# One mixing step, a bias product, a residual product and half of a weight split moved in an eight-core attention and mixture-of-experts block

## The chip, the cores and the metric

The kernel runs on the eight cores of one Trainium2 chip. Every core runs the same program on its own 256 of the 2048 tokens; nothing is exchanged between cores. The metric is the time on the device of the slowest core, in microseconds (us). Each core has TensorE (matrix products into PSUM), VectorE, ScalarE, GpSimd and SyncE, which work from their own queues in order and wait for each other through semaphores.

## What is computed

Four blocks with residuals, on x of 4 x 512 x 128, with a context of 4 x 32 x 128:

```
x = x + attention(layernorm(x), ctx)                  # 16 heads of 8, 32 keys
x = x + ffn0(layernorm(x))                            # 8 experts of 128x128, top 2, gates from a softmax, bias be
x = x + memory(ctx, layernorm(x))                     # shifts the tokens, appends a strided convolution of the first of them
x = x + ffn1(layernorm(x))                            # 8 experts, silu(x w1) * (x w3) by w2, H = 176, top 2
```

The gates of ffn0 weigh the experts' outputs and their biases: out = sum over e of gate_e * (x We_e + be_e). In ffn1 all eight experts are computed for all tokens and their hidden values are weighed by the gates, zero for those not picked.

## The kernel before

**Tiles.** A core's 256 tokens are two tiles of 128 rows, HEAD and TAIL. Everything before ffn1 runs by tile in the order `ORDER` = (TAIL, HEAD). The memory step needs the tail's normalised rows first, since the convolution reads them and its result lands in the head.

**Split operands.** Wide products use operands split into a high part (fp32r, by a copy) and a low part (the rest, by a subtraction), in three passes: `three_passes`, L696, L697 and L700. The low parts of the weights are made on GpSimd by `low_part` (L308), in two pieces of 768 and 640 columns for w1 and w3; the high parts of w1, w2 and w3 on ScalarE (L352). Products of single fp32 operands are two instructions each on TensorE.

**ffn0.** `experts` computes, per tile, the outputs of the eight experts in two halves of four. VectorE weighs and sums experts 0 to 3: `mix(t, e)`, L617, one step per expert and tile, running sum `mixed`. ScalarE weighs experts 4 to 7 (L405, `weighted`), and TensorE sums those and the bias product in PSUM: L840, four products with the identity, then L842, the transposed gates `gate0T` by `be_pad`. The bias product waits for ScalarE's copy of the gates (L411), which stands behind the tail's four scalings. VectorE then adds both sums: `second_input(t)`, L623, gives x2 and waits for `mix_psum`.

**Normalisations.** `deviation(k, ..)` on VectorE is `moments` (L452), `variance` (L456) and `offset` (L464); GpSimd raises to the power -0.5 (L304); VectorE's `normalise` (L472) applies it. k = 2 belongs to the memory step and k = 3 to ffn1. For k = 3 `centre` (L460) subtracts the mean while GpSimd works, and L656 multiplies by the factor. GpSimd's queue around it: subtraction of w1, `deviation(1)`, wait for the gates of ffn0 (`weight_ready`), subtraction of w3 in both pieces, `deviation(2)`, `deviation(3)` (each TAIL, then HEAD), wait for the gates of ffn1, subtraction of w2, then `hidden_lo` (L346) of seven chunks.

**TensorE behind ffn0.** `keep_clock` (L706) issues products of zeros whose result nobody reads. Then come the constant parts of the memory step (L847, L848), x2 of TAIL (L853), the transposed tail rows for the convolution (L857), the tail's shift (L858), x2 of HEAD (L853), the four products of the convolution (L862), the head's shift (L864), transposes of the centred and the normalised rows (L869, L803), the router's product (L883) and `residual(HEAD)` (L873), which puts x3 into the output's PSUM bank.

**ffn1.** `first(c)` makes the products with w1 and w3 for eleven chunks c of 128 hidden columns; `silu` on ScalarE and `gate_in` and `weigh` on VectorE turn them into `hidden`; ScalarE makes its high part (L427), GpSimd its low part (L346), and VectorE the last low part (L688). `second(c)` adds the products with w2. ScalarE copies the result to `yT` (L434), and one DMA stores it. `first(0)` waits for the high halves of both transposed tiles (`xT_hi`, ScalarE, L357).

**Early lines.** `V_aug` gets a column of masks by a VectorE copy (L565), while GpSimd zeroes `convZ` (L330).

Of the kernel before, what the change touches and what calls it, by code (L numbers as in the profile page):

```python
# [14 lines left out]
def block_program(nc, x_rows, qk_pack, bias_rows, vo_pack, ffn0_pack, be, conv_pack, ctx_rows, w13_pack, w2_pack, out):  # L15
# [3 lines left out]
    ACT = mybir.ActivationFunctionType  # L19
# [7 lines left out]
    D = 128  # L27
    TILES = x_rows.shape[1] // D
    S = TILES * P
# [7 lines left out]
    E = be.shape[0]  # L37
# [12 lines left out]
    HEAD, TAIL = 0, 1  # L50
# [9 lines left out]
    PIECES = (slice(0, P * ((NCH + 1) // 2)), slice(P * ((NCH + 1) // 2), EH))  # L60

    DVE_E = E // 2
# [16 lines left out]
    with es:  # L79
# [15 lines left out]
        ident = diagonals[:, P - CTX:2 * P - CTX]  # L95
# [22 lines left out]
        be_pad = sb("be_pad", [P, D])  # L118
        conv_w = sb("conv_w", [P, CONV, D])
        ctx_pad = sb("ctx_pad", [P, D])  # L120
        w13_in = sb("w13_in", [P, 2, EH])
# [5 lines left out]
        w3_p = [sb(f"w3_{s}", [P, EH], f32r) for s in ("hi", "lo")]  # L127
# [26 lines left out]
        x1, x2, x3 = [sb(f"x{k}", [P, TILES, D]) for k in (1, 2, 3)]  # L154
# [18 lines left out]
        gate0T = sb("gate0T", [P, S])  # L173
        weighted = sb("weighted", [P, TILES, E // 2, D])
# [11 lines left out]
        bank = [pair[i - i % 2][:, i % 2, :] for i in range(6)]  # L186
# [63 lines left out]
        def turn(t):  # L250

            return ORDER.index(t) + 1

        def cols(t):
            return slice(P * t, P * t + P)
# [34 lines left out]
        @block.gpsimd  # L290
        def _(pool):
            own = [0]

            def link(ins):

                own[0] += 1
                ins.then_inc(pool_step, 1)
                pool.wait_ge(pool_step, own[0])

            def deviation(k):  # L300

                for n, at in enumerate([slice(t, t + 1) for t in ORDER] if k in BY_TILE else [slice(0, TILES)]):
                    pool.wait_ge(var_ready[k], n + 1)
                    pool.tensor_tensor(rstd[:, k, at], var_eps[:, k, at], minus_half[:, at], ALU.pow).then_inc(rstd_ready[k], 1)  # L304

            def low_part(part, whole, at, high_ready, low_ready, n=1):
                pool.wait_ge(high_ready, n)
                pool.tensor_tensor(part[lo][:, at], whole[:, at], part[hi][:, at].bitcast(f32), ALU.subtract  # L308
                                   ).then_inc(low_ready, 1)

            pool.memset(minus_half[:, :], -0.5)
            link(pool.memset(diagonals[:, :], 0.0))
            pool.affine_select(out=diagonals[:, :], in_=diagonals[:, :], compare_op=ALU.not_equal, fill=1.0, base=P - CTX,
                               pattern=[[-1, 2 * P]], channel_multiplier=1).then_inc(ident_ready, 1)
            pool.memset(ones[:, :], 1.0).then_inc(ones_ready, 1)
            pool.memset(be_pad[:, :], 0.0).then_inc(pads_zeroed, 1)
            pool.memset(ctx_pad[:, :], 0.0).then_inc(pads_zeroed, 1)
            deviation(0)

            pool.wait_ge(masks_ready, 1)  # L320
            pool.wait_ge(xn_ready[0], TILES)
            for part, ready in ((hi, KT_hi), (lo, KT_lo)):
                pool.wait_ge(ready, 1)
                pool.tensor_tensor(K_all[part][:, :, :],
                                   KT_p[part][:, :].bitcast(f32).unsqueeze(1).broadcast_to([P, H, NKEY]),
                                   head_mask[:, :].unsqueeze(2).broadcast_to([P, H, NKEY]), ALU.mult
                                   ).then_inc(K_all_ready, 1)
            link(pool.memset(place_conv[:, :], 0.0))
            pool.memset(place_conv[0:1, P - COMP:P], 1.0).then_inc(places_ready, 1)
            pool.memset(convZ[:, :, :], 0.0).then_inc(convZ_zeroed, 1)  # L330
            for n, at in enumerate(PIECES0):
                low_part(ffn0_p, ffn0_in, at, ffn0_hi, ffn0_lo, n + 1)
            for n, at in enumerate(PIECES):
                low_part(w1_p, w13_in[:, 0, :], at, w1_hi, w1_lo, n + 1)
            deviation(1)
            pool.wait_ge(weight_ready, 1)
            for n, at in enumerate(PIECES):
                low_part(w3_p, w13_in[:, 1, :], at, w3_hi, w3_lo, n + 1)
            deviation(2)
            deviation(3)  # L340
            pool.wait_ge(gate_ready[1], 1)
            for n, at in enumerate(PIECES2):
                low_part(w2_p, w2_in, at, w2_hi, w2_lo, n + 1)
            for c in range(SPLITS - LAST):
                pool.wait_ge(hidden_hi, c // 2 + 1)
                pool.tensor_tensor(hidden_p[lo][:, c, :], hidden[:, c, :],  # L346
                                   hidden_p[hi][:, c, :].bitcast(f32), ALU.subtract).then_inc(hidden_lo, 1)

        @block.scalar
        def _(act):  # L350
# [51 lines left out]
            for t in ORDER:  # L402
                act.wait_ge(expert_psum, 2 * turn(t))
                for e in range(DVE_E, E):
                    act.activation(weighted[:, t, e - DVE_E, :], ps_experts[t][1][:, D * (e - E // 2):D * (e - E // 2) + D],  # L405
                                   ACT.Copy, scale=weight[:, t, e:e + 1]).then_inc(weighted_ready, 1)
                if turn(t) == 1:

                    act.wait_ge(gateT_zeroed, 1)
                    act.wait_ge(gateT_psum, 1)  # L410
                    act.activation(gate0T[0:E, :], ps_gate0T[0:E, 0:S], ACT.Copy).then_inc(gateT_ready, 1)  # L411
            act.wait_ge(convZ_psum, 1)
            act.wait_ge(convZ_zeroed, 1)
            act.activation(convZ[:, :, P - COMP:P], ps_convZ[:, 0:CTX].rearrange("p (c j) -> p j c", j=CONV), ACT.Copy
# [22 lines left out]
        def _(dve):  # L437
# [28 lines left out]
            def deviation(k, v, t):  # L466
                after(variance(k, t, moments(k, v, t)))
                offset(k, slice(t, t + 1))
# [142 lines left out]
            def mix(t, e):  # L611
                if e == 0:
                    dve.wait_ge(expert_psum, 2 * turn(t) - 1)
                else:
                    after(summed[t])
                before = mixed if e else x1
                summed[t] = step(dve.scalar_tensor_tensor(mixed[:, t, :], ps_experts[t][0][:, D * e:D * e + D],  # L617
                                                          weight[:, t, e:e + 1], before[:, t, :], ALU.mult, ALU.add))
# [5 lines left out]

            for e in range(DVE_E):
                for t in ORDER:
                    mix(t, e)

            second_input(TAIL)
            dve.wait_ge(x2_ready, 1)  # L630
            deviation(2, x2[:, TAIL, :], TAIL)
            second_input(HEAD)
            dve.wait_ge(x2_ready, TILES)

# [57 lines left out]
        def _(pe):  # L692
# [9 lines left out]
            def keep_clock(free_bank, n):  # L702


                for _ in range(n):
                    pe.matmul(free_bank[:, 0:S], idle_operand[:, 0:P], idle_operand[:, :], start=True, stop=True)  # L706
# [130 lines left out]
            for t in ORDER:  # L837
                for e in range(DVE_E, E):
                    pe.wait_ge(weighted_ready, (E - DVE_E) * (turn(t) - 1) + e - DVE_E + 1)
                    pe.matmul(ps_mix[t][:, 0:D], ident, weighted[:, t, e - DVE_E, :], start=(e == DVE_E), stop=False)  # L840
                pe.wait_ge(gateT_ready, 1)
                pe.matmul(ps_mix[t][:, 0:D], gate0T[:, cols(t)], be_pad[:, :], start=False, stop=True).then_inc(mix_psum, 1)  # L842

            keep_clock(bank[3], 5)
            pe.wait_ge(places_ready, 1)
            pe.wait_ge(ld_ctx, 16)
            pe.matmul(ps_moved[TAIL][:, 0:D], place_ctx, ctx_pad[:, :], start=True, stop=False)  # L847
# [23 lines left out]
            def residual(t):  # L871
                pe.wait_ge(x3_ready, turn(t))
                pe.matmul(ps_y[:, cols(t)], x3[:, t, :], ident, start=(turn(t) == 1), stop=False)  # L873
# [9 lines left out]
                last = pe.matmul(ps_logits[1][:, E * t:E * t + E], xc1T[:, cols(t)], ffn0_in[:, XW + E:XW + 2 * E],  # L883
                                 start=(turn(t) == 1), stop=(turn(t) == TILES))
            last.then_inc(logit_psum[1], 1)
            residual(HEAD)

            def first(c):
                if c == 2 * RING.index(4):
                    pe.wait_ge(below_ready[1], 1)  # L890
                if c >= 2 * len(RING):
                    pe.wait_ge(gated_ready, (c - 2 * len(RING)) // 2 + 1)
                for which, (part, low) in enumerate(((w1_p, w1_lo), (w3_p, w3_lo))):
                    for n, p in enumerate(PIECES):
                        if p.start == P * c:
                            pe.wait_ge(low, n + 1)
                    last = three_passes(h_bank(c, which), [w[:, P * c:P * c + P] for w in part], [a[:, :] for a in xT_p[1]],
                                        low_ready=xT_lo[1] if c + which == 0 else None)
                last.then_inc(h_psum, 1)
# [25 lines left out]
            pe.wait_ge(xT_hi[1], TILES)  # L925
            for c in range(NCH):
                first(c)
                if c == GATE_AT:
                    spread_gates()
            for c in SECOND:  # L930
# [62 lines left out]
```

## Time and profile before

| | |
|---|---|
| Time, median of 3 runs | 47.49 us (47.11 to 48.17) |
| The profiled execution's own time | 47.12 us |
| Its slowest core, core 7: span, mean granted clock | 45.3 us, 0.998 |
| The other cores' spans | 43.2 to 44.6 us |
| Busy share of the span (core 7): TensorE, VectorE, ScalarE, GpSimd | 87%, 64%, 47%, 55% |
| Chain that ended last: TensorE, GpSimd, DMA, VectorE, ScalarE | 59%, 12%, 8%, 6%, 5% |

The profile is of one execution on the slowest core; its times count from the span's start. A row gives the start, the duration, the engine (PE is TensorE, DVE is VectorE, ACT is ScalarE, POOL is GpSimd), the line, the operation, what it writes and reads, its shape and how many operations the row holds. The end of a matmul is modelled, and on TensorE the starts are overlapped: the distance from one start to the next is what an operation costs.

### The profile page before, as it was taken

The numbers are of one execution on the slowest core, as the hardware profiler recorded it, in microseconds if no ns is written. First come the engines' busy times: TensorE is split into PE (matmuls) and PEld (weight loads), VectorE is DVE, ScalarE is ACT, GpSimd is POOL, SyncE is SP. The second block draws the span as 40 slices with busy tenths as digits, with TensorE's granted clock in tenths as the row PEclk, the third lists the DMA queues.
The fourth block names the chain that finished last, engine by engine and source line by source line (L and its number), as shares of the span: only waits on it lengthen the run. The fifth ranks groups of instructions, "written<-read, shape, count | busy, mean of one in ns | idle before, by whom it ended". The sixth has DMA issues, their size and how long they took to land.

```text
span 45.3 us, 807 instructions; the slowest of 8 cores (43.2 to 45.3 us)
## 1 busy us (share of the span) xinstructions
PE 39.4 (87%) x263; PEld 35.5 (78%) x263; DVE 29.0 (64%) x118; ACT 21.3 (47%) x56; POOL 25.0 (55%) x37
## 2 busy tenths in 40 slices
PE   0592999999899998999999999799999999999700
PEld 0590959988799995886999898599999999978300
DVE  2827340789205478899998598789197989991000
ACT  3940224400599496744960100428975798700200
POOL 4705449902995999204999324300794499990000
PEclk9999999999999999999999999999999999999999
DMA  0391989999998200000000000000000000000012
GB/s 0 107 205 26 260 220 323 302 248 293 333 353 305 77 5 0 14 0 7 0 0 0 0 0 0 0 7 0 0 0 14 0 0 0 0 0 0 0 42 74
DMA packets 1350, 3.64 MB, mean 80 GB/s; under 512 B 169, under 2 KB 706, under 8 KB 1346
## 3 DMA queue, kind: packets, MB, share of 16 engines
q1 hardware_dynamic: 1346, 3.59, 28.0%
q8 instruction: 2, 0.03, 0.3%
q14 instruction: 2, 0.02, 0.1%
HBM read 3.46 MB, written 0.13 MB: 79 GB/s over the span
## 4 chain that ended last, share of the span: by engine, by line
PE 59%; POOL 12%; DMA 8%; DVE 6%; ACT 5%; issue 3%; SPq 1%; POOLq 0%; ACTq 0%
POOL hidden_lo L346 10%; DMA qk_in<-qk_pack 8%; PE banks L700 4%; PE banks L696 4%; PE banks L697 4%; PE banks L840 4%; PE banks L763 4%; PE bank L696 4%; PE banks L706 4%; PE bank L911 3%; PE bank L697 3%; PE bank L700 3%; PE bank L721 3%; POOL rstd L304 2%; PE banks L731 2%
## 5 line engine op out<-in xcount | busy, mean ns | idle before, releaser
L308 POOL TENSOR_TENSOR w_lo<-w_in,w_hi 128x768 fp32r<-128x768 f32 (+2 forms) x6 | 9.2, 1560 | 6.4 <-DVE gate_wide L529 3.2
L696 PE MATMUL banks<-x1T_hi,w_hi 128*128 128x256 f32 x22 | 6.4, 289 | 0.0
L304 POOL TENSOR_TENSOR rstd<-var_eps,minus_half 128x1 f32<-128x1 f32 (+1 forms) x7 | 4.0, 573 | 4.1 <-DVE var_eps L464 4.0
L700 PE MATMUL banks<-x1T_lo,w_hi 128*128 128x256 f32 x22 | 6.2, 282 | 0.0
L697 PE MATMUL banks<-x1T_hi,w_lo 128*128 128x256 f32 x22 | 6.2, 281 | 0.0
L346 POOL TENSOR_TENSOR hidden_lo<-hidden,hidden_hi 128x256 fp32r<-128x256 f32 x7 | 5.0, 740 | 1.2 <-ACT hidden_hi L427 1.2
L706 PE MATMUL banks<-idle_operand 128*128 128x256 f32 x17 | 4.1, 399 | 1.6 <-DVE idle_operand L536 1.6
L664 DVE TENSOR_TENSOR gated<-banks,silu_h 128x512 f32<-128x512 f32 (+1 forms) x6 | 3.8, 641 | 1.5 <-ACT silu_h L423 1.3
L706 PEld LDWEIGHTS banks<-idle_operand 128*128 128x128 f32 x17 | 3.4, 287 | 1.6 <-DVE idle_operand L536 1.6
L423 ACT ACTIVATE silu_h<-banks 128x256 f32<-128x256 f32 x11 | 3.9, 381 | 1.3 <-PE banks L700 1.3
L352 ACT ACTIVATE w_hi<-w_in 128x768 fp32r<-128x768 f32 (+2 forms) x6 | 4.2, 731 | 0.0
L696 PEld LDWEIGHTS banks<-x1T_hi,w_hi 128*128 128x128 f32 x22 | 4.1, 189 | 0.0
L697 PEld LDWEIGHTS banks<-x1T_hi,w_lo 128*128 128x128 f32 x22 | 4.1, 189 | 0.0
L700 PEld LDWEIGHTS banks<-x1T_lo,w_hi 128*128 128x128 f32 x22 | 4.1, 188 | 0.0
L671 DVE TENSOR_TENSOR hidden<-bank,gated 128x512 f32<-128x512 f32 (+1 forms) x6 | 3.8, 640 | 0.1
L308 POOL TENSOR_TENSOR ffn_lo<-ffn_in,ffn_hi 128x512 fp32r<-128x512 f32 (+1 forms) x2 | 2.7, 1352 | 2.0 <-DVE ffn_hi L578 2.0
L696 PE MATMUL bank<-hidden_hi,w_hi 128*128 128x256 f32 x8 | 2.7, 332 | 0.1
L427 ACT ACTIVATE hidden_hi<-hidden 128x512 fp32r<-128x512 f32 x4 | 2.5, 628 | 0.0
L700 PE MATMUL bank<-hidden_lo,w_hi 128*128 128x256 f32 x8 | 2.2, 280 | 0.0
L697 PE MATMUL bank<-hidden_hi,w_lo 128*128 128x256 f32 x8 | 2.2, 279 | 0.0
L840 PE MATMUL banks<-weighted,diagonals 128*128 128x128 f32 x16 | 2.1, 275 | 0.0
L452 DVE BATCH_NORM_STATS2 bn<-banks 128x6 f32<-128x128 f32 x4 | 1.2, 293 | 1.5 <-PE banks L793 0.9
(182 smaller groups left out, 104.8 us busy)
## 6 DMA issues: line engine op xcount, KB each, us to landing
w_in<-w_pack SPq DMA_DIRECT2D x3, 704.0 KB, 10.6
ffn_in<-ffn_pack SPq DMA_DIRECT2D x1, 520.0 KB, 5.9
conv_w<-conv_pack SPq DMA_DIRECT2D x1, 256.0 KB, 11.5
vo_in<-vo_pack SPq DMA_DIRECT2D x1, 192.0 KB, 3.9
qk_in<-qk_pack SPq DMA_DIRECT2D x1, 160.0 KB, 3.4
x<-x_rows SPq DMA_DIRECT2D x1, 128.0 KB, 2.3
out<-yT SPq DMA_DIRECT2D x1, 128.0 KB, 1.8
rows<-bias_rows SPq DMA_DIRECT2D x1, 1.5 KB
```

The costliest lines, as they stand in the source:

```text
L304: pool.tensor_tensor(rstd[:, k, at], var_eps[:, k, at], minus_half[:, at], ALU.pow).then_inc(rstd_ready[k], 1)
L308: pool.tensor_tensor(part[lo][:, at], whole[:, at], part[hi][:, at].bitcast(f32), ALU.subtract).then_inc(low_ready, 1)
L346: pool.tensor_tensor(hidden_p[lo][:, c, :], hidden[:, c, :], hidden_p[hi][:, c, :].bitcast(f32), ALU.subtract).then_inc(hidden_lo, 1)
L352: act.activation(part[hi][:, at], whole[:, at], ACT.Copy).then_inc(ready, 1)
L423: act.activation(silu_h[:, c, :], h_bank(c, 0), ACT.Silu).then_inc(silu_ready, 1)
L664: dve.tensor_tensor(gated[:, PAIRS[n], :], h_banks(PAIRS[n], 1), silu_h[:, PAIRS[n], :], ALU.mult).then_inc(gated_ready, 1)
L671: dve.tensor_tensor(hidden[:, PAIRS[n], :], ps_gate[:, 0:S].unsqueeze(1).broadcast_to([P, width, S]), gated[:, PAIRS[n], :], ALU.mult).the ...
L696: pe.matmul(o, lhs[hi], rhs[hi], start=start, stop=False)
L697: pe.matmul(o, lhs[lo], rhs[hi], start=False, stop=False)
L700: return pe.matmul(o, lhs[hi], rhs[lo], start=False, stop=stop)
L706: pe.matmul(free_bank[:, 0:S], idle_operand[:, 0:P], idle_operand[:, :], start=True, stop=True)
L840: pe.matmul(ps_mix[t][:, 0:D], ident, weighted[:, t, e - DVE_E, :], start=(e == DVE_E), stop=False)
```

## The change

On VectorE the last mixing step of HEAD (expert 3) moves from ahead of the tail's sum to behind the tail's moments, ahead of its variance. On TensorE the bias product moves from the end of each tile's sum to behind its first product, and ScalarE's copy of the gates moves from behind the tail's fourth scaling to behind its first. The first `keep_clock` behind the sums issues three products instead of five. `residual(HEAD)` moves from ahead of `first(0)` to behind it. On GpSimd the second piece of w3 moves behind both normalisations' powers.

```diff
@@ gpsimd @@
             pool.wait_ge(weight_ready, 1)
-            for n, at in enumerate(PIECES):
-                low_part(w3_p, w13_in[:, 1, :], at, w3_hi, w3_lo, n + 1)
+            low_part(w3_p, w13_in[:, 1, :], PIECES[0], w3_hi, w3_lo, 1)
             deviation(2)
             deviation(3)
+            low_part(w3_p, w13_in[:, 1, :], PIECES[1], w3_hi, w3_lo, 2)
             pool.wait_ge(gate_ready[1], 1)
@@ scalar @@
-                if turn(t) == 1:
-
-                    act.wait_ge(gateT_zeroed, 1)
-                    act.wait_ge(gateT_psum, 1)
-                    act.activation(gate0T[0:E, :], ps_gate0T[0:E, 0:S], ACT.Copy).then_inc(gateT_ready, 1)
+                    if turn(t) == 1 and e == DVE_E:
+
+                        act.wait_ge(gateT_zeroed, 1)
+                        act.wait_ge(gateT_psum, 1)
+                        act.activation(gate0T[0:E, :], ps_gate0T[0:E, 0:S], ACT.Copy).then_inc(gateT_ready, 1)
@@ vector @@
             for e in range(DVE_E):
                 for t in ORDER:
-                    mix(t, e)
+                    if (t, e) != (HEAD, DVE_E - 1):
+                        mix(t, e)
 
             second_input(TAIL)
             dve.wait_ge(x2_ready, 1)
-            deviation(2, x2[:, TAIL, :], TAIL)
+            n = moments(2, x2[:, TAIL, :], TAIL)
+            mix(HEAD, DVE_E - 1)
+            after(variance(2, TAIL, n))
+            offset(2, slice(TAIL, TAIL + 1))
             second_input(HEAD)
@@ tensor @@
-                    pe.matmul(ps_mix[t][:, 0:D], ident, weighted[:, t, e - DVE_E, :], start=(e == DVE_E), stop=False)
-                pe.wait_ge(gateT_ready, 1)
-                pe.matmul(ps_mix[t][:, 0:D], gate0T[:, cols(t)], be_pad[:, :], start=False, stop=True).then_inc(mix_psum, 1)
-
-            keep_clock(bank[3], 5)
+                    last = pe.matmul(ps_mix[t][:, 0:D], ident, weighted[:, t, e - DVE_E, :], start=(e == DVE_E), stop=(e == E - 1))
+                    if e == DVE_E:
+                        pe.wait_ge(gateT_ready, 1)
+                        pe.matmul(ps_mix[t][:, 0:D], gate0T[:, cols(t)], be_pad[:, :], start=False, stop=False)
+                last.then_inc(mix_psum, 1)
+
+            keep_clock(bank[3], 3)
...
             last.then_inc(logit_psum[1], 1)
-            residual(HEAD)
...
             for c in range(NCH):
                 first(c)
+                if c == 0:
+                    residual(HEAD)
                 if c == GATE_AT:
                     spread_gates()
```

## Rows read from the trace of the kernel before

**Rows 1.** Chain of waits, core 7: start, us, what; the part behind TensorE.

```profile
34.74 0.38 ACT silu_h L423
...
37.19 2.88 POOL hidden_lo L346 x4
```

**Rows 2.** Timeline of TensorE, core 7: start, us, engine, line, operation.

```profile
22.73 0.39 PE L842 MATMUL banks<-be_pad,gate0T 128*128 128x128 f32 x2
...
23.99 0.84 PE L706 MATMUL banks<-idle_operand 128*128 128x256 f32 x5
...
25.43 0.23 PE L857 MATMUL banks<-diagonals,xn 16*128 16x16 f32 x1
...
29.74 0.47 PE L873 MATMUL bank<-diagonals,x 128*128 128x128 f32 x2
29.96 0.37 PE L696 MATMUL banks<-x1T_hi,w_hi 128*128 128x256 f32 x1
30.17 0.28 PE L697 MATMUL banks<-x1T_hi,w_lo 128*128 128x256 f32 x1
```

**Rows 3.** Timeline of VectorE, core 7, around the sums and the last normalisation.

```profile
22.83 0.34 DVE L617 SCALAR_TENSOR_TENSOR mixed<-banks,weight,mixed 128x128 f32<-128x128 f32 x1
23.23 0.29 DVE L623 TENSOR_TENSOR x<-banks,mixed 128x128 f32<-128x128 f32 x1
23.55 0.29 DVE L452 BATCH_NORM_STATS2 bn<-x 128x6 f32<-128x128 f32 x1
23.88 0.18 DVE L456 BATCH_NORM_AGGREGATE mean_var<-bn 128x2 f32<-128x6 f32 x1
24.10 0.15 DVE L464 TENSOR_SCALAR var_eps<-mean_var 128x1 f32<-128x1 f32 x1
24.34 0.29 DVE L623 TENSOR_TENSOR x<-banks,mixed 128x128 f32<-128x128 f32 x1
...
24.95 0.34 DVE L472 TENSOR_SCALAR xn<-x,mean_var,rstd 128x128 f32<-128x128 f32 x1
...
28.34 0.28 DVE L656 TENSOR_SCALAR xn<-xc,rstd 128x128 f32<-128x128 f32 x1
28.82 0.29 DVE L656 TENSOR_SCALAR xn<-xc,rstd 128x128 f32<-128x128 f32 x1 [0.21 <-POOL rstd L304]
```

**Rows 4.** Timeline of GpSimd, core 7: w3, then the powers of k = 2 and 3.

```profile
21.06 3.35 POOL L308 TENSOR_TENSOR w_lo<-w_in,w_hi 128x768 fp32r<-128x768 f32 x2 [2.65 <-DVE weight L526]
24.36 0.56 POOL L304 TENSOR_TENSOR rstd<-var_eps,minus_half 128x1 f32<-128x1 f32 x1
...
28.24 0.55 POOL L304 TENSOR_TENSOR rstd<-var_eps,minus_half 128x1 f32<-128x1 f32 x1 [0.68 <-DVE var_eps L464]
```

**Rows 5.** Timeline of ScalarE, core 7: scalings, copy of the gates, transposes' high halves.

```profile
21.01 1.14 ACT L405 ACTIVATE weighted<-bank,weight 128x128 f32<-128x128 f32 x4 [0.60 <-DVE weight L526]
22.02 0.36 ACT L411 ACTIVATE gate0T<-banks 8x256 f32<-8x256 f32 x1
...
29.12 0.69 ACT L357 ACTIVATE x1T_hi<-banks 128x128 fp32r<-128x128 f32 x2
```

**Rows 6.** Groups by line and shape, core 7: count, busy us, mean ns of one.

```profile
L308 POOL TENSOR_TENSOR w_lo<-w_in,w_hi 128x640 fp32r<-128x640 f32 x2 | 3.1, 1560 | 0.0
L460 DVE TENSOR_SCALAR xc<-banks,mean_var 128x128 f32<-128x128 f32 x4 | 1.4, 342 | 0.0
L656 DVE TENSOR_SCALAR xn<-xc,rstd 128x128 f32<-128x128 f32 x2 | 0.6, 280 | 0.2 <-POOL rstd L304 0.2
```

**Rows 7.** Timelines of GpSimd and VectorE: core 5 (7.7 us), core 7 (8.6 us).

```profile
7.71 0.52 POOL L330 MEMSET convZ<- 128x512 f32 x1
7.71 0.56 DVE L565 COPY V_aug<-key_head_mask 128x16 f32<-128x16 f32 x1
...
8.55 0.53 POOL L330 MEMSET convZ<- 128x512 f32 x1
8.79 0.33 DVE L565 COPY V_aug<-key_head_mask 128x16 f32<-128x16 f32 x1
```

## What I expect of the change, and why

> **What bounds the kernel now.** I read the span and clock of each core first, then the chain of waits, then each engine's timeline of core 7, the slowest (span 45.3 us, clock 0.998). That profiled execution took 47.12 us, so 1.8 us lie around the span. From the first expert product at 29.96 to the end of c = 4 in `second`, TensorE has no idle time: all of it is work, and what starts late ends late. The chain leaves TensorE only at `silu` of c = 5 (34.74), goes through ScalarE's `hidden_hi` (L427) to GpSimd's `hidden_lo`, the last four of which end at 40.07, and comes back [rows 1]. Both branches hang on the same thing, TensorE's products from c = 1 to c = 5. So whatever moves these moves the end one for one. They themselves hang on the last normalised tile: pow of HEAD 28.24 to 28.80 on GpSimd [rows 4], `xn` of HEAD at 28.82 on VectorE [rows 3], then transpose, copy, first product. The change works ahead of that point and on both sides of it.
>
> **Part 1, the tail tile's sum earlier.** The tail's sum L623 starts at 23.23, and the change takes one mixing step L617 (22.83 in before) from ahead of it. With that step gone VectorE would be free about 0.26 us earlier, but the sum also waits for TensorE: the bias product L842, last of the tail's five pairs of matmuls, starts at 22.73 and ends at 23.12 [rows 2, 3]. L623 follows by 0.11. That VectorE was not what held it I take from L656 at 28.34: it too has two satisfied waits ahead of it, and it starts before the operation ahead of it has ended, while L623 starts 0.06 after the mixing step's end (22.83 + 0.34) [rows 3]. Moving the bias product inside the sum reorders the same five pairs; their last still ends at 23.12 if ScalarE keeps up. ScalarE's scalings are 0.26 us apart from 21.01; its copy of the gates (0.36 us) now stands after the first and waits for its transposes until about 21.35, so the tail's last scaling ends near 22.5, and its matmul starts no sooner than 22.73 [rows 2, 5]. This edit is hidden by 0.2 us; were that gone, it would cost the excess alone. So the tail's sum stays at 23.23: gain nothing (bound from the other side, if VectorE was the holder: 0.26 earlier).
>
> The removed step comes back between the tail's moments (23.55) and its variance. It starts about 0.22 after the moments and holds the queue for 0.26, where the variance otherwise started at 23.88; the offset thus goes from 24.10 to 24.25, its end to 24.40. In before, pow of TAIL at 24.36 had two releasers at once, that offset and the end of the w3 subtraction (21.06 + 3.35 = 24.41) [rows 3, 4]. With half of the w3 work taken away GpSimd is free near 22.9, so it waits for the offset: pow at 24.50, end 25.05, tail's `xn` at 25.07 instead of 24.95, that is +0.12. The head's sum (24.34) waits for TensorE and does not move.
>
> TensorE was the holder of the next step in before: the transpose L857 starts at 25.43, though `xn` of TAIL is done at 25.29, and by the usual 0.05 it could have started at 25.34. Two fewer clock-keeping matmuls (five take 0.84 in the row, 0.12 apart) put TensorE's queue 0.24 earlier, at 25.19 [rows 2, 3]. Now `xn` decides: 25.41 + 0.05 = 25.46. Part 1 and the shorter keeping together are therefore **+0.03 us** (bounds: -0.20 if the tail's sum comes 0.26 earlier after all, +0.12 if the transpose followed `xn` by 0.14 as the row reads).
>
> **Part 2, residual(HEAD) behind first(0).** Its two matmuls L873 start at 29.74, and first(0) follows at 29.96: 0.22 us. They cost less than that, since the first product needs the high half of the head's transpose, which ScalarE ends at 29.12 + 0.69 = 29.81 [rows 2, 5]. Without the residual there the product starts at 29.86, so 0.12 us of TensorE stand empty. Behind first(0) the residual still takes 0.22, and after such fp32 matmuls the next pair of fp32r starts is 0.21 apart (29.96 to 30.17) instead of 0.12: +0.09. From c = 1 on: **+0.21 us**. What c = 0 gains (0.10) is not passed on, since the chain leaves TensorE at c = 5 [rows 1] and that lies behind the residual either way. Bounds: 0 if the hole does not open, 0.3 if the switch is paid twice.
>
> **Part 3, half of w3 behind all normalisations.** The subtraction of 640 columns takes 1.56 us [rows 6]. It issues no DMA. It moves past four pow operations; behind it waits the w2 subtraction, which begins only when the gates are ready, over 3 us after the pow. So GpSimd's own queue has room. But its start is now the end of the pow of HEAD, just where VectorE's `xn` of HEAD is released. Back-to-back GpSimd operations start up to 0.05 before the one ahead has ended in the rows (24.36 against 24.41) [rows 4]; `xn` starts 0.02 after it [rows 3, 4]. GpSimd is first by some 0.06.
>
> What two such operations do to each other stands early in the trace. On core 5 VectorE's copy L565, of 16 elements in SBUF, and GpSimd's memset L330 both start at 7.71: the copy takes 0.56 and ends 0.04 after the memset. On core 7 the copy starts 0.24 later, takes 0.33, and ends again 0.04 after it [rows 7]. So the copy stood still until GpSimd was through, and at equal starts GpSimd won. The Trainium skill, "SBUF — State Buffer", section "Who interferes with whom", gives this as an exclusive lock on a port pair, held for the whole instruction, against VectorE operations in a two-port mode or with two SBUF inputs; for the copy the trace agrees (0.56 and 0.33 us).
>
> Is `xn` (L656) such an operation? It takes 280 ns, where the same tensor_scalar out of PSUM (L460) takes 342 [rows 6]. Same operation, same 128 columns, 62 ns less: I take it to stream its elements two at a time, the missing 62 ns being the half it saves, and the other half, some 62 ns, what it still streams. By the Trainium skill, "VectorE: DVE Perf Modes", section "Mode 2×_2P — use both read ports for one tensor", an fp32 tensor_scalar from SBUF to SBUF does so; the trace agrees, by the 280 ns. One row speaks against: `xn` of TAIL at 28.34 lies inside the pow of HEAD (28.24 to 28.80) and takes its usual 0.28. I read that as pow, one element per partition, not holding the ports while it computes. By the skill's whole-instruction rule alone that `xn` should have ended after 28.80, and the trace does not show it.
>
> Price if it collides: the subtraction runs 28.78 to 30.34 (with the 0.03), `xn` of HEAD then needs the copy's 0.04 and its own 0.06 of streaming: end 30.44 instead of 29.14 (28.82 + 0.29 + 0.03). That is **+1.30 us**, with nothing beside it: transpose, copy and first product all wait. Bounds: 0 if VectorE gets in first (GpSimd then starts its reads up to 0.2 late, which nobody waits for), 1.45 if the copy's 0.04 and the full 0.28 both follow.
>
> **Sum.** 45.3 + 0.03 + 0.21 + 1.30 = 46.84 us of span, + 1.8 = 48.66. The median of before (47.49) is 0.37 above its profiled execution, the lowest run equals it; I take 0.15 on top: **48.8 us**, forecast: slower.
>
> **The rivals.**
> - *No collision (not slower).* VectorE's `xn` of HEAD takes the ports first, or does not need them. For it: the pow row above, and a lead of only 0.06 us; it decides once GpSimd's first read comes later than that of `xn`. Against: the tie on core 5. Time: 47.12 + 0.24 = 47.36, with the runs' spread 47.1 to 47.7. Chance 0.33.
> - *Part 1 gains.* The tail's sum does start 0.26 earlier, TensorE's 0.24 is used, and no collision: 47.12 - 0.20 + 0.21 = 47.1; with collision 48.4. Chance 0.07 in all, mostly beside the first rival; over 2% faster would need 0.95 us, which no edit holds: 0.03.
> - *The clock falls.* In a collision TensorE has some 1.5 us without work right before its densest stage. The granted clock of the page is at its higher level (2.4 GHz) even after the idle start, so I hold this for unlikely; the products from 29.96 to 34.7 at 1.2 GHz would cost up to 4.7 us more, over 53 us. Chance 0.03.
> - *Collision as summed.* Chance 0.57.
>
> **Range.** 47.3 to 49.3: below it reaches the no-collision case, above the collision with its 1.45 and the spread of the runs. The collision's own range is 48.4 to 49.3. A difference of 2% (0.95 us) is about what a measurement of this kernel can tell from no change. Faster 0.03, within it 0.37, slower 0.60.
>
> **What would show it.** The L656 row of HEAD: 0.28 or about 1.6 us. L623 of TAIL still 0.11 behind the tail's last matmul; pow of TAIL 0.12 to 0.15 later against L623; L857 about where it was against L842; first(0) after a small hole of TensorE, and 0.2 more between first(0) and first(1). If L656 stays short the main term is wrong; if it is long and the span is not, something behind it had slack that I have not seen.

## The result, and the profile after

The changed kernel takes 50.08 us in the median (49.63 to 50.78), the kernel before on the same chip 47.3 us: ratio 1.056, 95% interval 1.0375 to 1.0744. Every ratio leaves out slow executions (over 1.5% above the fastest of their kernel, or with one die more than 1% behind the other at a lower clock), so it is not the quotient of the medians. Slower, as forecast, but by 2.8 us where I had 1.5, and outside my range (up to 49.3). The profiled execution took 49.63 us. Its cores come first (start to end, mean granted clock of TensorE):

```profile
core 0: 46.2 us, clock 0.963
core 1: 47.9 us, clock 0.962
core 2: 47.4 us, clock 0.963
core 3: 46.0 us, clock 1.000
core 4: 45.4 us, clock 1.000
core 5: 46.0 us, clock 0.963
core 6: 47.6 us, clock 0.964
core 7: 47.7 us, clock 0.964
```

Six cores have a clock of 0.962 to 0.964 in the mean, two have the full one; in the profile before, none was under 0.995. That is the first sign of something beside the collision. The collision itself is in VectorE's timeline of core 1, the slowest, around the last normalisation (it answers to [rows 3]; L656 is L660 now):

```profile
22.91 0.29 DVE L623 TENSOR_TENSOR x<-banks,mixed 128x128 f32<-128x128 f32 x1 [0.31 <-PE banks L844]
23.24 0.29 DVE L452 BATCH_NORM_STATS2 bn<-x 128x6 f32<-128x128 f32 x1
23.45 0.33 DVE L617 SCALAR_TENSOR_TENSOR mixed<-banks,weight,mixed 128x128 f32<-128x128 f32 x1
...
24.72 0.35 DVE L472 TENSOR_SCALAR xn<-x,mean_var,rstd 128x128 f32<-128x128 f32 x1
...
28.03 0.28 DVE L660 TENSOR_SCALAR xn<-xc,rstd 128x128 f32<-128x128 f32 x1
28.51 1.55 DVE L660 TENSOR_SCALAR xn<-xc,rstd 128x128 f32<-128x128 f32 x1 [0.20 <-POOL rstd L304]
```

and in GpSimd's ([rows 4]):

```profile
27.93 0.55 POOL L304 TENSOR_TENSOR rstd<-var_eps,minus_half 128x1 f32<-128x1 f32 x1 [0.67 <-DVE var_eps L464]
28.45 1.53 POOL L308 TENSOR_TENSOR w_lo<-w_in,w_hi 128x640 fp32r<-128x640 f32 x1
```

The subtraction starts 0.03 before the power ends, 0.06 ahead of `xn` of HEAD, and `xn` takes 1.55 us instead of 0.29: it ends 0.08 after the subtraction. All eight cores show 1.54 or 1.55. TensorE's timeline of core 1 tells the rest ([rows 2]; L700, L701 and L807 are the L696, L697 and L803 of before):

```profile
28.36 0.33 PE L807 MATMUL banks<-diagonals,xn 128*128 128x128 f32 x1
30.12 0.33 PE L807 MATMUL banks<-diagonals,xn 128*128 128x128 f32 x1 [1.42 <-DVE xn L660]
...
31.62 0.41 PE L700 MATMUL banks<-x1T_hi,w_hi 128*128 128x256 f32 x1
31.83 0.41 PE L701 MATMUL banks<-x1T_hi,w_lo 128*128 128x256 f32 x1
...
34.33 0.28 PE L700 MATMUL banks<-x1T_hi,w_hi 128*128 128x256 f32 x1
34.45 0.28 PE L701 MATMUL banks<-x1T_hi,w_lo 128*128 128x256 f32 x1
```

TensorE stands empty for 1.42 us, and after that its products start 0.21 us apart instead of 0.12, until about 34.0. The stretches of core 1 show the granted clock beside it (the columns are the stretch, its length, busy us and count of PE, PEld, DVE, ACT and POOL, granted clock, DMA share, GB/s), and below them the same two stretches of core 4:

```profile
28.00:30.00 2.00, 0.63 (x3) 0.28 (x2) 1.79 (x4) 0.55 (x2) 1.98 (x2) 1.00 0.01 4
30.00:32.00 2.00, 1.88 (x10) 1.86 (x11) 1.56 (x13) 0.58 (x3) 0.00 (x0) 0.64 0.00 0
32.00:34.00 2.00, 2.00 (x12) 2.00 (x11) 0.85 (x7) 1.59 (x2) 1.03 (x1) 0.51 0.00 0
34.00:36.00 2.00, 2.00 (x19) 2.00 (x18) 0.69 (x1) 1.16 (x3) 1.50 (x2) 1.00 0.00 0
...
30.00:32.00 2.00, 2.00 (x18) 1.97 (x18) 1.71 (x14) 1.35 (x2) 0.08 (x1) 1.00 0.00 0
32.00:34.00 2.00, 2.00 (x20) 2.00 (x19) 1.04 (x2) 1.52 (x6) 2.00 (x2) 1.00 0.00 0
```

The clock went down to its lower level (0.5, 1.2 GHz) after the gap and stayed there for some three microseconds; where it was low throughout, TensorE has 12 matmuls in the stretch and core 4 has 20. On core 4, with the same gap (1.43 us), it did not go down.

**A ruler.** The time up to the tail's sum L623 differs between cores and traces by up to 3 us (20.94 to 22.91 here, 21.07 to 23.23 before, 20.89 to 23.90 in all traces); what lies behind it hardly does. So I measure each kernel from the start of L623 of TAIL to the end of the span, on all eight cores. Before: 22.05 to 22.17 us (core 7: 45.3 - 23.23 = 22.07). After, the two cores with the full clock: 23.54 and 23.55 (core 4: 45.4 - 21.86), the six others: 24.99 to 25.19 (core 1: 47.9 - 22.91). Spans are read to 0.1 us, so small differences are taken from the means of the cores: 22.09 before, 23.55 and 25.08 after. So the collision and the small edits cost 1.46 us, and the clock another 1.5. The ruler sees nothing ahead of L623; there the distance from the gates (L526) to L623 serves, 2.42 to 2.44 us on all cores before and after.

### The profile page after: what moved, and what is told of

It reads as the page before. It is cut to its first block, busy times and chain, and to the rows that moved or that the text cites. A ratio compares the mean times of both kernels' runs of the same rounds, so it can differ in the third digit from the quotient of the medians.

```text
span 47.9 us, 803 instructions; the slowest of 8 cores (45.4 to 47.9 us)
## 1 busy us (share of the span) xinstructions
PE 40.5 (85%) x261; PEld 36.3 (76%) x261; DVE 30.1 (63%) x118; ACT 21.8 (46%) x56; POOL 25.0 (52%) x37
## 4 chain that ended last, share of the span: by engine, by line
PE 55%; POOL 13%; DVE 11%; DMA 7%; ACT 4%; issue 4%; SPq 1%; DVEq 0%; POOLq 0%
POOL hidden_lo L346 9%; DMA qk_in<-qk_pack 7%; PE banks L700 6%; PE banks L701 5%; PE banks L704 5%; PE banks L767 4%; POOL rstd L304 3%; DVE xn L660 3%; PE bank L700 3%; PE bank L916 3%; PE bank L725 3%; DVE bn L452 2%; PE bank L701 2%; PE bank L704 2%; PE banks L710 2%
## 5 line engine op out<-in xcount | busy, mean ns | idle before, releaser
L700 PE MATMUL banks<-x1T_hi,w_hi 128*128 128x256 f32 x22 | 7.1, 324 | 0.0
L701 PE MATMUL banks<-x1T_hi,w_lo 128*128 128x256 f32 x22 | 6.7, 306 | 0.0
L704 PE MATMUL banks<-x1T_lo,w_hi 128*128 128x256 f32 x22 | 6.7, 305 | 0.0
L700 PEld LDWEIGHTS banks<-x1T_hi,w_hi 128*128 128x128 f32 x22 | 4.8, 217 | 0.0
L701 PEld LDWEIGHTS banks<-x1T_hi,w_lo 128*128 128x128 f32 x22 | 4.7, 215 | 0.0
L704 PEld LDWEIGHTS banks<-x1T_lo,w_hi 128*128 128x128 f32 x22 | 4.7, 214 | 0.0
L700 PE MATMUL bank<-hidden_hi,w_hi 128*128 128x256 f32 x8 | 2.7, 333 | 0.1
L701 PE MATMUL bank<-hidden_hi,w_lo 128*128 128x256 f32 x8 | 2.2, 280 | 0.0
L844 PEld LDWEIGHTS banks<-weighted,diagonals 128*128 128x128 f32 x16 | 2.1, 191 | 0.1
```

Source lines behind the costliest of these rows:

```text
L700: pe.matmul(o, lhs[hi], rhs[hi], start=start, stop=False)
L701: pe.matmul(o, lhs[lo], rhs[hi], start=False, stop=False)
L704: return pe.matmul(o, lhs[hi], rhs[lo], start=False, stop=stop)
L844: last = pe.matmul(ps_mix[t][:, 0:D], ident, weighted[:, t, e - DVE_E, :], start=(e == DVE_E), stop=(e == E - 1))
```

## The experiments

My theory after the result: two things in a row, the exclusion of `xn` of HEAD by the late w3 subtraction, and, only because of the gap that it opens, the fall of TensorE's clock. Rivals: that parts 1 and 2 carry a part of it (two clock-keeping products fewer), and that the clock fell from late GpSimd work or the load of eight cores. Each experiment's ruler is that of its profiled execution.

**e1, third part undone.**

```diff
-            low_part(w3_p, w13_in[:, 1, :], PIECES[0], w3_hi, w3_lo, 1)
+            for n, at in enumerate(PIECES):
+                low_part(w3_p, w13_in[:, 1, :], at, w3_hi, w3_lo, n + 1)
             deviation(2)
             deviation(3)
-            low_part(w3_p, w13_in[:, 1, :], PIECES[1], w3_hi, w3_lo, 2)
```

> The changed kernel with its third part undone: both pieces of w3 are subtracted ahead of the powers of k = 2 again; parts 1 and 2 stay. Theory (collision of the late w3 subtraction with VectorE's xn of HEAD, and TensorE's clock falling in the pause that follows): xn of HEAD takes 0.28 us again, every core's granted clock is back at 0.99 to 1.0, and the ratio to before is near 1.005 (the +0.24 us of my sum for parts 1 and 2). Rival (parts 1 and 2 carry a good part of the loss: two clock-keeping products fewer and an empty stretch before first(0)): the clock stays near 0.96 on most cores and the ratio is 1.03 or more.

Measured: ratio 1.0018 (0.9958 to 1.0077), `xn` 0.28 to 0.29, clocks 0.994 to 1.0 in the profiled execution, ruler 22.28 to 22.33 us. The whole visible loss is the third part's; parts 1 and 2 cost 0.22 us by the ruler (mean 22.31 against 22.09).

**e2, third part alone** (the same lines put into the kernel before).

> The kernel before with the third part alone: the second piece of w3 is subtracted behind all powers, nothing else changes. Theory: xn of HEAD takes some 1.55 us, the clock falls to about 0.96 on most cores, ratio 1.045 to 1.06. Rival (the clock falls because the change also takes two clock-keeping products away): xn long, clock 0.99 or more, ratio near 1.028 (1.3 of 47.1 us).

Measured: ratio 1.0637 (1.0481 to 1.0793), `xn` 1.54 or 1.55; in the profiled execution four cores at 0.963 (ruler 24.82 to 24.92), four at 1.0 (23.27 to 23.37, in the mean 1.23 more than before). Five clock-keeping products instead of three do not save the clock. In its four executions three, four, six and seven cores fell.

**e3, the gap filled.**

```diff
-            transposed(1, xn[NORM[1]], xn_ready[NORM[1]])
+            for t in ORDER:
+                pe.wait_ge(xn_ready[NORM[1]], turn(t))
+                pe.transpose(ps_xT[t][:, 0:P], xn[NORM[1]][:, t, :], ident).then_inc(xT_psum[1], 1)
+                if t == TAIL:
+                    keep_clock(bank[7], 12)
```

> The changed kernel with twelve clock-keeping products of zeros (0.12 us each, 1.4 us) between the transposes of the tail's and the head's normalised rows, where TensorE stood empty. They end about when xn of HEAD does. Theory: xn of HEAD stays near 1.55 us, the granted clock stays at 1.0 on all cores, the ratio to before is 1.03 to 1.035 (collision 1.3 us and 0.2 us of the other parts): what is left out against the changed kernel's 1.056 is the price of the clock, some 1.2 us. Rival (the clock fell for another reason, such as the load of all eight cores): clock still near 0.96, ratio near 1.056.

Measured: ratio 1.038 (1.0289 to 1.0471), clock 0.999 or 1.0 on every core of all four executions, `xn` 1.58 or 1.59. Ruler 23.58 to 23.66, against 24.99 to 25.19 on the changed kernel's fallen cores. Zeros that nobody reads bring back 1.5 us. From TensorE's timeline of core 5:

```profile
28.73 0.33 PE L887 MATMUL banks<-diagonals,xn 128*128 128x128 f32 x1
28.82 1.68 PE L710 MATMUL bank<-idle_operand 128*128 128x256 f32 x12
30.54 0.33 PE L887 MATMUL banks<-diagonals,xn 128*128 128x128 f32 x1
```

**e4, the subtraction waits for `xn` of HEAD.**

```diff
             deviation(3)
+            pool.wait_ge(xn_ready[NORM[1]], TILES)
             low_part(w3_p, w13_in[:, 1, :], PIECES[1], w3_hi, w3_lo, 2)
```

> The changed kernel, but GpSimd waits for xn of HEAD before it subtracts the second piece of w3; same place in its queue otherwise. Theory (the two operations exclude each other, and only the order of their starts decides): xn of HEAD 0.28 us, clock 1.0, ratio near 1.005; the subtraction then ends some 1.9 us after the power and the w2 one follows as before. Rival (any large GpSimd operation in that stretch slows VectorE's copies and routing): xn short, but the x1T_lo and routing rows longer, ratio 1.01 to 1.03.

Measured: ratio 1.0062 (0.9998 to 1.0126), `xn` 0.28 or 0.29, clock 0.993 to 1.0, ruler 22.27 to 22.37: as with w3 early. GpSimd's timeline (core 3, L660 is L661 there) shows the large operation still in the stretch, 0.4 us later, and below it stands a small operation of VectorE's routing:

```profile
27.91 0.55 POOL L304 TENSOR_TENSOR rstd<-var_eps,minus_half 128x1 f32<-128x1 f32 x1 [0.67 <-DVE var_eps L465]
28.86 1.55 POOL L308 TENSOR_TENSOR w_lo<-w_in,w_hi 128x640 fp32r<-128x640 f32 x1 [0.40 <-DVE xn L661]
...
30.19 0.26 DVE L503 TENSOR_TENSOR below<-logits 128x20 f32<-128x20 f32 x1
```

Of VectorE's copies and routing beside it only this one is longer: it takes 0.25 or 0.26 us on all cores instead of the 0.18 of e1, and ends 0.04 behind the subtraction, as `xn` did 0.08 behind it. The end of the span does not show it. The place in the queue was free; what cost the time was who started first at `xn`.

**e6, the pause without the collision** (kernel before, w3 early).

```diff
+                if t == HEAD:
+                    dve.memset(pause[:, :], 0.0)
                 dve.tensor_scalar(xn[k][:, t, :], xc[1][:, t, :], rstd[:, k, t:t + 1], None, ALU.mult
...
```

`pause` has 1440 columns that nobody reads.

> The kernel before with a memset of 1440 unused columns (about 1.5 us) on VectorE ahead of xn of HEAD; w3 is subtracted early as before. It delays xn of HEAD by some 1.25 us without any late GpSimd work. Theory (the clock falls because TensorE stands empty for about 1.4 us, whoever causes it): granted clock near 0.96 on most cores, 0.5 for some 3.5 us behind the pause, ratio 1.045 to 1.06. Rival (the late GpSimd work or its collision is needed for it): clock 1.0, ratio near 1.027.

Measured: ratio 1.0587 (1.0497 to 1.0678). The memset took 1.26 us, TensorE was empty for 1.55 us, and the clock fell on four, four, five and four cores of its four executions (ruler 24.93 to 25.04 on the fallen cores, 23.44 to 23.51 on the others). No late GpSimd work is needed. Stretches of core 5, same columns as above:

```profile
28.00:30.00 2.00, 0.45 (x5) 0.37 (x4) 1.73 (x4) 0.47 (x3) 0.00 (x0) 1.00 0.01 4
30.00:32.00 2.00, 2.00 (x15) 2.00 (x15) 1.56 (x14) 1.06 (x3) 0.00 (x0) 0.76 0.00 0
32.00:34.00 2.00, 2.00 (x11) 2.00 (x11) 0.98 (x2) 1.38 (x3) 1.52 (x1) 0.50 0.00 0
34.00:36.00 2.00, 2.00 (x17) 2.00 (x17) 0.61 (x2) 0.97 (x3) 1.01 (x2) 0.88 0.04 8
```

**e7, a smaller late piece:** kernel before with the last 256 columns of w3 behind the powers.

```diff
-            for n, at in enumerate(PIECES):
-                low_part(w3_p, w13_in[:, 1, :], at, w3_hi, w3_lo, n + 1)
+            third = (PIECES[0], slice(PIECES[1].start, EH - 2 * P), slice(EH - 2 * P, EH))
+            low_part(w3_p, w13_in[:, 1, :], third[0], w3_hi, w3_lo, 1)
+            low_part(w3_p, w13_in[:, 1, :], third[1], w3_hi, w3_lo, 2)
             deviation(2)
             deviation(3)
+            low_part(w3_p, w13_in[:, 1, :], third[2], w3_hi, w3_lo, 2)
...
```

TensorE gets one more wait, for this last piece, ahead of the chunks that read it.

> The kernel before with only the last 256 columns of w3 subtracted behind all powers (0.74 us instead of 1.53). Theory for the collision: xn of HEAD ends with the subtraction, so it takes about 0.77 us, 0.5 us later than before. For the clock two cases are open: if a pause of some 0.65 us is enough, granted clock 0.96 on some cores and a ratio of 1.03 or more; if not, clock 0.99 to 1.0 and a ratio near 1.010. I lean to the second. Rival (a fixed price for any late w3 work, not one by its length): xn about 1.5 us.

Measured: `xn` 0.74 on all cores, so the wait follows the length of the subtraction (0.72):

```profile
28.35 0.28 DVE L658 TENSOR_SCALAR xn<-xc,rstd 128x128 f32<-128x128 f32 x1
28.84 0.74 DVE L658 TENSOR_SCALAR xn<-xc,rstd 128x128 f32<-128x128 f32 x1 [0.21 <-POOL rstd L304]
```

TensorE was empty for 0.62 us and the clock stayed at 0.993 or above in all four executions. The ruler gives 22.45 to 22.60, 0.45 us more than before, as `xn` ends 0.45 later. The ratio, 1.0266 (1.0192 to 1.0341), is larger than these 0.45 us (1.010) and my expectation missed it; in the one execution that has a trace the excess does not lie behind the tail's sum. Where it comes from stays open.

**e5, another form of `xn`.**

```diff
-                dve.tensor_scalar(xn[k][:, t, :], xc[1][:, t, :], rstd[:, k, t:t + 1], None, ALU.mult
+                dve.tensor_scalar(xn[k][:, t, :], xc[1][:, t, :], rstd[:, k, t:t + 1], ones[:, 0:1], ALU.mult, ALU.mult
...
```

VectorE also waits, earlier, for the column of ones to be there.

> The changed kernel with one edit: xn of k = 3 gets a second scalar operand, a column of ones, as the tensor_scalar of k = 2 has two. That one takes 0.34 us out of SBUF as well as PSUM, so I expect the longer form not to stream two elements at a time. The late w3 subtraction stays where it is. Theory (the exclusion holds only against the two-at-a-time form): xn of HEAD takes 0.34 us beside the running subtraction, clock 1.0, ratio near 1.008. Rival (any VectorE operation that reads and writes SBUF waits for GpSimd there): xn of HEAD again about 1.55 us or more, ratio near 1.055.

Measured, on core 0:

```profile
28.23 0.34 DVE L661 TENSOR_SCALAR xn<-xc,rstd,ones 128x128 f32<-128x128 f32 x1
28.72 1.54 DVE L661 TENSOR_SCALAR xn<-xc,rstd,ones 128x128 f32<-128x128 f32 x1 [0.15 <-POOL rstd L304]
```

My theory of this run fell. The longer form (0.34 on TAIL) waits just as long. The median is 50.36 us, the ruler 23.58 and 23.59 on two cores and 24.92 to 25.20 on the six whose clock fell, as in the changed kernel. So the short duration of 280 ns was no proof of which operations are excluded. (If the second scalar alone costs the 60 ns, two elements may still be streamed at a time; no run separates that.)

**e9, `xn` from PSUM.**

```diff
-                dve.tensor_scalar(xn[k][:, t, :], xc[1][:, t, :], rstd[:, k, t:t + 1], None, ALU.mult
+                dve.tensor_scalar(xn[k][:, t, :], ps3[t], mean_var[:, k, t, 0:1], rstd[:, k, t:t + 1], ALU.subtract, ALU.mult
```

> The changed kernel with xn of k = 3 made from the rows in PSUM (subtract the mean, multiply by the factor, in one tensor_scalar) instead of from the centred rows in SBUF; the late w3 subtraction stays. The run with a second scalar operand showed that the longer form waits too, so the two-at-a-time streaming is not what decides. New theory (what decides is that input and output both lie in SBUF): from PSUM xn of HEAD takes 0.34 us beside the running subtraction, the clock stays at 0.99 to 1.0, span behind the tail's sum +22.3 to +22.4 us as without collision. Rival (every tensor_scalar of VectorE waits there, also from PSUM): xn again about 1.55 us.

Measured: ratio 1.0056 (0.9984 to 1.0128), clock 0.993 or above in all ten executions. Both operations of line 660, then GpSimd's subtraction that runs beside the second (core 7):

```profile
L660 DVE TENSOR_SCALAR xn<-banks,mean_var,rstd x2: 403/406/409, 28.2 to 28.7; 128x128 f32<-128x128 f32 x2
```

```profile
28.61 1.54 POOL L308 TENSOR_TENSOR w_lo<-w_in,w_hi 128x640 fp32r<-128x640 f32 x1
```

TAIL without and HEAD with the subtraction differ by 6 ns. With the source in PSUM nothing waits, though the output is in SBUF all the same. It took 0.41 rather than the 0.34 I had expected, with or without company, and the ruler, 22.40 to 22.59, lies a little above the 22.3 to 22.4 that I had named.

**e8, three clock-keeping products alone,** and **e10, the residual alone,** split the 0.22 us of parts 1 and 2.

```diff
-            keep_clock(bank[3], 5)
+            keep_clock(bank[3], 3)
```

> The kernel before with the first stretch of clock-keeping at three products instead of five, nothing else. Theory from the rows (TensorE's queue, not xn of TAIL, held the tail's transpose at 25.43): that transpose comes 0.05 to 0.14 us earlier against the tail's sum, and everything behind it with it; ratio 0.997 to 1.0, not measurable in the time, readable in the rows. The clock stays at 0.99 to 1.0. Rival (the two products keep the clock): clock below 0.99 on some cores and a ratio over 1.01.

```diff
-            residual(HEAD)
...
                 first(c)
+                if c == 0:
+                    residual(HEAD)
```

> The kernel before with residual(HEAD) behind first(0), nothing else. From the rows: first(0) starts 0.1 us earlier against xn of HEAD, the end of the span 0.2 us later (+22.3 instead of +22.07 behind the tail's sum, on every core). Rival (the 0.24 us of the kernel with w3 early come from part 1): end of the span unchanged.

Measured for e8: `xn` of HEAD starts 0.07 to 0.10 earlier against L623, ruler 21.98 to 22.05, so 0.08 gained; clock 0.993 or above. The ratio, 1.0076 (1.0006 to 1.0147), lies the other way and not in the interval I had named; the trace shows no loss behind the tail's sum. I call its time undecided. For e10, of which there is one execution: the first product 0.11 earlier behind `xn`, ruler 22.26 to 22.35, +0.21 us.

**e11, the gap half filled:** e3 with `keep_clock(bank[7], 6)`.

> The changed kernel with six instead of twelve products of zeros between the transposes of TAIL and HEAD, so TensorE stands empty for about 0.7 us instead of 1.4 (none with twelve). The late 256 columns left the clock alone with 0.62 us. Theory (the length without work decides): clock 1.0 on all cores, ratio as with twelve, 1.03 to 1.04. Rival (any gap of this size right before the dense stage is enough at times): 0.96 on some cores in some of the runs, ratio 1.045 or more.

Measured: ratio 1.0422 (1.0341 to 1.0503), TensorE empty for 0.72 to 0.75 us, clock 0.998 or above on every core of all four executions, ruler 23.55 to 23.65, the same as with twelve. Half the filling is enough here.

No version beat the kernel before by more than can be measured.

## Why the prediction was right and wrong

- **The tail's sum does not move: right.** From the gates (L526) to L623 it is 2.42 to 2.44 us before and after, and VectorE now stands idle 0.31 us ahead of L623, with TensorE named as what it waits for. The scalings kept up.
- **Mixing step behind the moments, +0.12 on `xn` of TAIL, +0.03 in all: right in sign, small in size.** The tail's `xn` starts 1.81 us behind L623 instead of 1.72 ([rows 3]: 24.95 - 23.23), +0.09; in e1 `xn` of HEAD starts 0.01 later. That the shorter clock-keeping would have given 0.08 alone (e8) and the mixing step takes it back is now measured.
- **Residual behind first(0), +0.21: right.** e10 has it at +0.21 alone, e1 at +0.22 with part 1.
- **The collision, +1.30: right.** Lead of GpSimd 0.06 us, `xn` 1.55, end 1.27 later by the ruler of L623 (7.15 against 5.88 on cores 1 and 7), span 1.23 longer in e2 and 1.46 with the small edits where I had 1.54. It was the likeliest case, by a chance of 0.57; no core escaped it. The premise that two-at-a-time streaming decides was not confirmed: e5 waits without the short duration. What the runs separate is the source: out of SBUF `xn` waited in two forms (e5), out of PSUM it did not (e9). The Trainium skill, "SBUF — State Buffer", section "Who interferes with whom", has whoever comes second block fully; e7 against e2 (0.74 and 1.55 us beside 0.72 and 1.53) agrees with that, and is no case of shared bandwidth. That the power on one element does not block (TAIL's `xn` inside it, 0.28) held in every trace; e5's and e9's forms took 0.34 and 0.40 there.
- **The clock: the step that failed.** I named it as a rival ("In a collision TensorE has some 1.5 us without work right before its densest stage"), gave it a chance of 0.03 and nothing in the sum, since "the granted clock of the page is at its higher level (2.4 GHz) even after the idle start". That the start's clock is full says nothing of a gap in the middle of work. It fell on three to seven of eight cores in every execution of the changed kernel, and as the time is that of the slowest core, one is nearly enough. Given the collision its chance should have been near one: in all sixteen executions with such a gap (the changed kernel, e2, e5, e6) it fell on some cores. Its price was mis-sized as well, the other way: "up to 4.7 us" assumed the lower level for the whole stage, measured is 1.5, since the higher level came back after some three microseconds. The Trainium skill, "TensorE: Matmul & The Clock Gate", section "Part 1: The HAM clock gate", says that the clock depends on how busy TensorE has lately been; e6 (pause, no collision: falls) and e3 (collision, no pause: stays) agree.
- **The sum.** Without the clock it holds: 1.54 us forecast, 1.46 by the ruler on the cores that kept the clock, 1.5 in e3 on all cores. That e3's median, 48.68 us, meets my 48.66 so closely is luck, since the part ahead of L623 moves the times by more than that and e3's own kernel before has 47.02. The clock's 1.5 us on top is what took the time out of the range.

## What to carry to other kernels

Before a large GpSimd operation is moved, look which VectorE operation is released at the very place where it will start: with its source in SBUF, it can stand still for the whole of the other. One wait (e4) or a PSUM source (e9) avoids it. Price a stall of TensorE not only by its length but by what follows: in front of this dense stage, 1.4 us of nothing cost 1.5 us more on the cores whose clock fell, and a few products of zeros in the gap brought that back. And where the front of a kernel varies by microseconds, measure from an event behind it: 0.08 and 0.2 us were readable there, which the ratios could not show.

## What the runs showed that I had not expected

- Empty stretches of TensorE of 0.62 us (e7) and 0.72 to 0.75 us (e11) never lowered the clock in four executions each; 1.37 us (e5), 1.42 us (changed kernel, e2) and 1.55 us (e6) lowered it in every execution, but on three to seven of the eight cores, though all cores had the same gap in the traces. Which cores, changed from one execution to the next. Why the others escaped is open, and lengths in between were not tried.
- A lower mean clock also occurs without such a gap: in one of e1's ten executions, and in four of the nineteen of the kernel before beside them, two neighbouring cores had 0.950 to 0.957, and none of these took over 47.3 us. They have no trace, so where that fall lay is open; two of the six cores counted in one execution of e2 (0.951 and 0.950) may be of this kind.
- A routing operation of VectorE on 128x20 elements in SBUF (L503 in e4) is held to the end of the running subtraction too.
- A tensor_scalar of 0.34 us out of SBUF (e5) is held by the same GpSimd operation as the one of 0.28 us.
- With TensorE busy in the gap, `xn` in the collision took 1.58 to 1.59 us instead of 1.54 to 1.55, and the subtraction 1.56 to 1.58 instead of 1.53 (e3).
